# A macaron transformer block: attention contexts packed into 768 rows by DMA, output projection over 6 chunks of rows

### What does this kernel compute?

```python
x = x + 0.5 * ffn(layernorm(x))        # r = sigmoid(xr @ Wr.T); out = r * (relu(xk @ Wk.T)**2 @ Wv.T)
x = x + attn(layernorm(x))
x = x + 0.5 * ffn(layernorm(x))

def attn(h):                           # D = 1024, 16 heads of 64, rank 48
    x = layernorm(h)
    Q = x @ q_U @ q_V + q_b;  K = x @ k_U @ k_V + k_b;  V = (x @ v_U) @ v_V + v_b   # per head
    ctx = softmax(causal(Q @ K.T / 8)) @ V
    h = h + (ctx @ out_U) @ out_V + out_b
    x2 = layernorm(h)
    return h + gelu(x2 @ fc1_U @ fc1_V + fc1_b) @ fc2_U @ fc2_V + fc2_b
```

### What does the change do?

`dve_norm` writes a normalised block into a staging tile `cs[j]`; SyncE then copies the 24 value rows of each of the four groups to their place in a 768-row `CN[j]` of 6 chunks, 4 or 5 transfers a block (a group that crosses a chunk's border takes two), 144 in all. `AoT` holds 768 columns a chunk, its eviction picks 24 of each 32, `W` has 12 units, and `OP` sums over 6 chunks. VectorE's operation that adds the bias row to the reloaded residual (`dve_hs`), for tiles 8 to 15, moves from between tiles 2 to 9 to behind tiles 7 and 11.

```diff
-    CN = [at("CN%d" % b, NP * TB, BF16, (40, 48, 56, 160)[b]) for b in range(NB)]
+    CN = [at("CN%d" % b, 6 * TB, BF16, (40, 48, 56, 160)[b]) for b in range(NB)]
+    cs = [at("cs%d" % b, TB, BF16, (46, 54, 62, 166)[b]) for b in range(NB)]
...
-    fill([(STEPS * 7, STEPS * 7 + 13, ("W", hc, h)) for hc in range(NP) for h in range(2)],
-         STEPS * 7, STEPS * 7 + 13, lambda g: 2.1)
+    fill([(STEPS * 7, STEPS * 7 + 13, ("W", hc, h)) for hc in range(6) for h in range(2)],
+         STEPS * 7, STEPS * 7 + 13, lambda g: 1.6)
...
-                m = pe.matmul(bank[:, :], AoT[:, 1024 * jc + 128 * p:1024 * jc + 128 * (p + 1)],
+                m = pe.matmul(bank[:, :], AoT[:, 768 * jc + 128 * p:768 * jc + 128 * (p + 1)],
...
-            m = dve.tensor_copy(AoT[:, 1024 * u[1] + TB * u[2]:1024 * u[1] + TB * (u[2] + 1)],
-                                bank[:, :])
+            dst = AoT[:, 768 * u[1] + 384 * u[2]:768 * u[1] + 384 * (u[2] + 1)]
+            m = dve.tensor_copy(dst.rearrange("p (g e) -> p g e", e=HQ),
+                                bank[:, :].rearrange("p (g e) -> p g e", e=32)[:, :, 0:HQ])
...
-        dve.tensor_tensor(CN[j][:, TB * p:TB * (p + 1)], CT[k % 2][:, :], rb[k % 2][:, :],
+        if p:
+            dve.wait_ge(d_pk[j], 16 * packs(p))
+        dve.tensor_tensor(cs[j][:, :], CT[k % 2][:, :], rb[k % 2][:, :],
                           ALU.mult)._wait_ge(c_rb, k + 1).then_inc(c_n, 1)
...
+    def pieces(p):
+        out = []
+        for q in range(4):
+            r0 = 96 * p + HQ * q
+            n = min(HQ, 128 - r0 % 128)
+            out.append((q, 0, r0, n))
+            if n < HQ:
+                out.append((q, n, r0 + n, HQ - n))
+        return out
+
+    def packs(p):
+        return sum(len(pieces(i)) for i in range(p))
+
+    def sp_pack(sp, k):
+        p, j = k // 4, k % 4
+        sp.wait_ge(c_n, k + 1)
+        for q, i, r, n in pieces(p):
+            sp.dma_start(CN[j][r % 128:r % 128 + n, TB * (r // 128):TB * (r // 128 + 1)],
+                         cs[j][32 * q + i:32 * q + i + n, :]).then_inc(d_pk[j], 16)
+
+    def sp_phase1(sp):
+        for k in range(32):
+            sp_pack(sp, k)
...
             if t % 4 == 0:
-                pe.wait_ge(c_n, 29 + b)
+                pe.wait_ge(d_pk[b], 16 * packs(NP))
...
-            for p in range(NP):
+            for i in range(6):
                 for h in range(2):
                     m = pe.matmul(bank[:, TB * h:TB * (h + 1)],
-                                  CN[b][:, TB * p + 128 * (t % 4):TB * p + 128 * (t % 4 + 1)],
-                                  Wo[:, D * p + TB * h:D * p + TB * (h + 1)],
-                                  start=p == 0, stop=p == NP - 1)
+                                  CN[b][:, TB * i + 128 * (t % 4):TB * i + 128 * (t % 4 + 1)],
+                                  Wo[:, D * i + TB * h:D * i + TB * (h + 1)],
+                                  start=i == 0, stop=i == 5)
...
-            if t >= 2 and t + 6 < NT:
-                dve_hs(dve, t + 6)
             if t in (7, 11, 15):
                 dve_op_rs(dve, t)
+            if t in (7, 11):
+                for i in range(1, 5):
+                    dve_hs(dve, t + i)
...
             sp_phase0(sp)
+            sp_phase1(sp)
             sp_phase2(sp)
```

More of the change, by code:

```diff
@@ L252, in build_program @@
     rb = [at("rb%d" % i, TB, F32, 172 + 2 * i) for i in range(2)]
-    Wo = at("Wo", NP * D, BF16, 0)
+    Wo = at("Wo", 6 * D, BF16, 0)
     oU = at("oU", CH * 768, BF16, 88)
-    AoT = at("AoT", 6 * 1024, BF16, 72)
+    AoT = at("AoT", 6 * 768, BF16, 72)
     oB = at("oB", 6 * 128, BF16, 192)
@@ L329, in build_program @@
     d_oU, d_oV = sem("d_oU"), sem("d_oV")
+    d_pk = [sem("d_pk%d" % b) for b in range(NB)]
     d_s = [sem("d_s%d" % t) for t in range(NT)]
```

### Where does the old version spend its time?

How to read it: one execution, slowest core, us unless ns; L and a number is a source line. 1 busy time by engine, 2 the same in 40 slices (tenths; PEclk the granted TensorE clock), 3 DMA queues, 4 the chain that set the end, 5 groups by cost and what they waited for, 6 DMA issues and landing times.

```text
span 1118.7 us, 15182 instructions; the slowest of 8 cores (1112.6 to 1118.7 us)
## 1 busy us (share of the span) xinstructions
PE 1047.6 (94%) x5514; PEld 438.9 (39%) x5514; DVE 549.6 (49%) x1011; ACT 537.1 (48%) x646; POOL 196.8 (18%) x189
## 2 busy tenths in 40 slices
PE   3999968899999999898998999999999999999995
PEld 1444423343333333333333444444444444444442
DVE  6478949555545545556367972012030334743511
ACT  2336243356777777876765435333423354332220
POOL 2031404300000001110022317670000000113113
PEclk9899989999999999999999999999999999999998
DMA  8974292552110105750068889952120016032211
GB/s 161 203 205 117 35 192 81 95 132 58 20 20 1 20 7 86 99 75 1 1 174 202 119 109 138 206 108 38 25 52 1 1 38 113 11 104 82 52 55 76
DMA packets 89734, 92.62 MB, mean 83 GB/s; under 512 B 66112, under 2 KB 70336, under 8 KB 88384
## 3 DMA queue, kind: packets, MB, share of 16 engines
q0 software_dynamic: 20112, 52.74, 26.4%
q1 hardware_dynamic: 69552, 38.92, 14.7%
HBM read 91.94 MB, written 16.78 MB: 97 GB/s over the span
## 4 chain that ended last, share of the span: by engine, by line
PE 73%; DVE 14%; issue 4%; ACT 4%; DMA 3%; SPq 1%; POOLq 0%; POOL 0%; DVEq 0%; ACTq 0%
PE ub L900 10%; PE db L1372 10%; PE db L1338 9%; PE db L352 6%; PE sd L1030 6%; PE ct L1065 6%; PE db L378 5%; PE db L366 5%; PE db L1310 4%; PE ub L908 3%; DVE st L417 3%; PE db L1351 3%; PE db L1325 2%; PE ub L948 2%; DMA zTa<-zt 2%
## 5 line engine op out<-in xcount | busy, mean ns | idle before, releaser
L1040 ACT ACTIVATE AT<-sd 128x1024 bf16<-128x1024 f32 (+1 forms) x320 | 267.8, 897 | 97.0 <-PE sd L1030 96.6
L1421 ACT ACTIVATE HM<-db,csts 128x512 bf16<-128x512 f32 x128 | 80.7, 684 | 139.0 <-PE db L1338 139.0
L1372 PE MATMUL db<-HM,f2U 128*128 128x512 bf16 x512 | 120.3, 379 | 1.6 <-ACT HM L1421 1.6
L1338 PE MATMUL db<-P,f1V 128*128 128x512 bf16 x512 | 120.3, 379 | 0.1
L1030 PE MATMUL sd<-Qr,Kr 64*128 64x512 bf16 (+3 forms) x640 | 93.4, 353 | 7.9 <-ACT AT L1040 7.5
L1065 PE MATMUL ct<-AT,VA 128*64 128x512 bf16 (+3 forms) x640 | 90.1, 361 | 3.3 <-DVE AT L1047 3.3
L1372 PEld LDWEIGHTS db<-HM,f2U 128*128 128x128 bf16 x512 | 49.9, 98 | 62.5 <-issue 3.3
L1338 PEld LDWEIGHTS db<-P,f1V 128*128 128x128 bf16 x512 | 50.0, 98 | 60.8 <-issue 0.8
L1513 DVE CAST P<-db 128x1024 bf16<-128x1024 f32 x4 | 4.9, 1224 | 138.3 <-PE db L1372 138.3
L900 PE MATMUL ub<-x1T,Wq 128*128 128x512 bf16 x256 | 67.2, 382 | 2.0 <-DVE tta L406 1.8
L378 PE MATMUL db<-wv,KAa 128*128 128x512 bf16 x256 | 57.7, 387 | 10.4 <-DVE tta L406 9.8
(11 more groups left out here) (155 smaller groups left out, 1332.3 us busy)
## 6 DMA issues: line engine op xcount, KB each, us to landing
S<-xs POOLq DMA_DIRECT2D x32, 512.0 KB, 12.0
xs<-X SPq DMA_DIRECT2D x4, 2048.0 KB, 8.6
x_out<-S SPq DMA_DIRECT2D x16, 512.0 KB, 2.7
wr<-wrT POOLq DMA_DIRECT2D x4, 1024.0 KB, 18.9
X<-x_in SPq DMA_DIRECT2D x2, 2048.0 KB, 14.5
f1V<-fc1V POOLq DMA_DIRECT2D x16, 256.0 KB, 4.8
f2U<-fc2U POOLq DMA_DIRECT2D x32, 128.0 KB, 6.8
X<-x_in SPq DMA_DIRECT2D x4, 512.0 KB, 8.1
```

Source lines behind the costliest of these rows:

```text
L1040: act.activation(c3(AT[q % 4])[:, :, off:TB], c3(SD[q % 2])[:, :, off:TB], AF.Exp, scale=0.125)._wait_ge(a_qk, q + 1).then_inc(a_exp, 1)
L1338: m = pe.matmul(bank[:, TB * e:TB * (e + 1)], f1V[ic // 8][:, 1024 * pc + 128 * (ic % 8):1024 * pc + 128 * (ic % 8 + 1)], P1[b][:, TB * pc ...
L1372: m = pe.matmul(DB[2 + p2 // 2][:, TB * (p2 % 2):TB * (p2 % 2 + 1)], f2U[ic // 8][:, 512 * (ic % 8) + 128 * p2:512 * (ic % 8) + 128 * (p2 ...
L1421: m = act.activation(HM[i % 4][:, TB * e:TB * (e + 1)], DB[job_db[("H", b, i)]][:, TB * e:TB * (e + 1)], AF.Gelu_apprx_tanh, bias=scol("fc ...
```

### How long did it take before?

| | before |
|---|---|
| time, median of 3 runs | 1122.38 us (1119.45 to 1156.99) |
| the profiled execution's own time | 1120.26 us |
| its span in the trace | 1118.7 us |
| TensorE busy | 1047.6 us, 94% of the span |
| VectorE / ScalarE / GpSimd busy | 549.6 / 537.1 / 196.8 us |
| chain that ended last | TensorE 73%, VectorE 14%, ScalarE 4%, DMA 3% |
| output projection (L1310), 256 matmuls | 57.3 us |

### What was expected?

The prediction took TensorE to bound the kernel before and after the change; 5.5 + 4.5 + 6.9 = 17 us off about 1122 gave 1105 us, range 1100 to 1114.

### Faster or slower?

Run time stayed within half a per cent, down by 0.38%.

| | before | after |
|---|---|---|
| time, median of 9 runs each | 1122.53 us | 1117.56 us |
| ratio, 95% interval | | 0.9962 [0.9944, 0.9979] |
| the profiled execution's own time | 1120.26 us | 1116.36 us |
| its span (slowest core) | 1118.7 us | 1114.8 us |
| projection matmuls (PE busy) | 256, 57.3 us | 192, 41.9 us |

A forecast was written before the change was run, and what follows sets the result against it.

The forecast's parts named there:

- 24 merged-weight matmuls fewer in the last head pair: Last head pair: TensorE sets the pace, so dropping 24 of 96 merged-weight matmuls counts whole, 5.5 us.
- The first eight output tiles: Output projection up to FC1's first job: VectorE paces these tiles at 2.99 us each; 4.5 us gained, then a TensorE gap.
- the three that were counted: VectorE's chain before FC1's first job: moving the bias away takes it off three tiles, about 1.2 us each, 3.6 us.
- Two later groups of output tiles: Output projection's last two groups of four tiles: at TensorE's rate, 3.45 us less for each, 6.9 us together.
- The gap lowers TensorE's clock: Strongest way to end slower: after the new gap, eight tiles' 96 matmuls take twice as long, about 1126 us; slower 0.03.
- The 144 added transfers cost nothing: SyncE's queue: 144 small transfers have a whole pair of slack before buffer reuse; the last four precede the first transpose.

### Why was the prediction wrong?

**The main cause.** The change took the forecast work off TensorE, but the shorter projection also released the `fc2_U` loads earlier, into the DMA transposes that FC1 waits for; FC1's first job gained nothing from eight shorter output tiles. With those loads held until tile 3's transposes had landed, and nothing else touched, the stretch from the first projection matmul to FC1's first job fell from 30.6 to 22.8 us (mean of the cores), and the kernel took 1111.2 us where the change took 1117.6 (ratios to the kernel before, each from executions beside its own: 0.9925 and 0.9962, with intervals that just touch; the stretch itself, 22.1 to 24.8 us over the cores against 27.3 to 35.5, leaves no doubt). With the hold set later, until tile 7's, the wait moved to the FC1 job whose transposes then met the loads. In the kernel before, the same hold changed nothing (ratio 1.0002).

The steps of the forecast, against means over the cores:

- *24 merged-weight matmuls fewer in the last head pair, TensorE paces it: 5.5 us.* Right: the attention is 5.1 us shorter (373.2 to 368.1).
- *The first eight output tiles, paced by VectorE: FC1's first job 4.5 us earlier.* This step failed, in its last link. VectorE's chain did end sooner: the transpose of tile 3 was issued 19.8 us after the first projection matmul instead of 24.8, 5.0 us earlier. But the forecast kept the transpose itself at the 4.50 us that it took before; over the cores its mean went from 4.2 to 10.7 us, and it took 13.57 us on the slowest core. FC1 waited 6.5 to 13.1 us, and the stretch grew by 1.2 us (29.4 to 30.6). The forecast asked which engine sets the pace and left out what a faster one sets free: the two loads are issued when the fourth and the eighth tile are done, and the eighth was done 21.4 us after the first projection matmul instead of 29.8. Which of the two loads costs more was not tested apart. With both held until tile 3's transposes had landed, the step gave 6.6 us (29.4 to 22.8), more than its 4.5. The bias counts for less in that than forecast: two bias operations stood in the chain before, not the three that were counted, and with the loads held until tile 7's transposes had landed, putting the bias back made this stretch 2.3 us longer (22.9 to 25.2), against 3.6 us forecast.
- *Two later groups of output tiles, 3.45 us less each: 6.9 us.* Each did fall (13.81 to 10.36 us on the slowest cores), but the stretch from FC1's first job to the next stage fell by 3.9 us only (48.6 to 44.7). On the slowest core 1.5 us went to FC1's first job at a lower clock (8.56 us instead of 7.07), and 1.0 us to a wait that wasn't there before: the last tiles now end with VectorE's and ScalarE's chain, so the first `fc1_V` matmul waits for ScalarE's copy of the FC1 job just before it.
- *The gap lowers TensorE's clock*, named as the way to end slower: the gap came and the granted clock was 0.82 behind it, but only for FC1's first job, not for eight tiles at half rate: the 48 matmuls behind that job took 10.36 us, 0.216 each as before.
- *The 144 added transfers cost nothing*: of these, the last pair's 16 were tested. With them taken out the kernel took 1116.4 us, the time of the change. The other 128 were not taken out; the attention's 5.1 us of the 5.5 forecast leave them little room.

The terms give 5.1 - 1.2 + 3.9 = 7.8 us on the mean core, with 0.5 us from the stretches on either side, and the dies' medians fell by 8.2 to 8.3. Of the 9.1 us that these terms fall short of 16.9, 5.7 are the failed step's. The time fell by less still, since it is the slowest core's, and the cores that were 6 us apart are 13.5 us apart. How badly loads and transposes meet differs from core to core: the stretch from the first projection matmul to FC1's first job spans 27.3 to 35.5 us over the cores, before 28.4 to 31.1. The rest is not the change's: the slowest core also came to its scores 8.3 us behind the fastest one, in a stage that the change doesn't touch (the cores were 5.7 us apart there before). That the forecast's work was sized right is likely and not shown: in the run with loads held until tile 7, the core with the least wait did the stretch from the projection to `fc1_V` in 65.9 us instead of 78.0, 12.1 us less, where 4.5 + 6.9 = 11.4 were forecast; but that is one core of eight, and their mean was 7.2 us less.

Left open: a place for the loads where they meet no transposes was not found or tried, and with the bias put back alone the kernel took 1113.4 us, which may be a real gain over the change (the intervals just overlap) and has no cause shown. If it is real, moving the bias, meant to help, cost time beside the loads.

### What carries over to other kernels?

When a stage gets shorter, list the transfers that its instructions release and look what they will run beside; a wait of 0.3 us for a transfer in the trace before is a warning, since that transfer is next to set the pace. The duration of a transfer is read for the traffic that it ran beside, and isn't a constant to carry into the sum. Holding back bulk loads until an urgent transfer has landed helps only as far as the next urgent one, as the two holds showed; spacing the loads between the urgent transfers is the next thing to try, and was not tried here.

### What did the runs show of the hardware?

A DMA transpose of one tile (128x1024, bf16) landed in 3.03 to 3.14 us with no load beside it (tiles 0 to 3, all cores, in the three runs of the changed kernel with held loads). Beside the `fc2_U` loads the transpose of tile 3 took 8.2 to 14.9 us in the changed kernel, though the loads are issued by another engine on another queue. The Trainium skill, "DMA: Bandwidth & Descriptors", section "Issuing engines are not separate DMA queues", states that transfers started by different engines run on the same 16 DMA engines and interleave. The trace agrees: a longer hold of GpSimd's loads moved the delay of SyncE's transposes with it.

Bytes don't show this load: between the projection's start and FC1's first job the DMA share rose from 0.81 to 1.16 while the rate rose only from 143 to 155 GB/s. Beside the loads SyncE's own issue of a transpose became long too, 6.60 us for one of tiles 8 to 11 in the run with loads held until tile 7, where the shortest took 1.2.
